# Attention: GpSimd's sums of probabilities in halves of 512 queries; linear attention: denominators four chunks at a time

## The chip, the cores and the metric

The kernel runs on one core of one Trainium2 chip. The time is device microseconds of one execution; the time before is the median of three runs. The profile is that of one further execution. Of TensorE's two clock levels, 1.2 and 2.4 GHz, the profile tells by the granted share which one holds.

## What is computed

Two layers on one image of 512 channels by 64x64 pixels (N = 4096 pixels), all in fp32. Layer 0 is group norm, softmax attention over all pixels with 16 heads of 32 channels, an output product and the residual. Layer 1 is ReLU linear attention over the channels and over a 5x5 depthwise convolution of them, a product, batch norm and the residual. Cut to what matters here:

```python
# layer 0
attn = softmax(einsum('bhnd,bhmd->bhnm', q, k) * scale, axis=-1)   # 16 heads, 4096 x 4096 each
out = einsum('bhnm,bhmd->bhnd', attn, v)
out = (conv1x1(out, wo, bo) + q_in) / sqrt(2)
# layer 1
qkv = einsum('oc,bchw->bohw', w_qkv, x)                            # 3 * 512 channels
qkv_ms = concatenate([qkv, aggreg(qkv, w_dw, w_pw)], axis=1)       # aggreg: 5x5 depthwise, then 8x8 mixes
q, k, v = relu(q), relu(k), v                                      # 64 heads of 8 channels, each part
vk = einsum('bhdn,bhen->bhde', concat([v, 1]), k)
out = einsum('bhde,bhen->bhdn', vk, q)
out = out[:, :, :-1] / (out[:, :, -1:] + 1e-15)                    # numerator / denominator
out = batch_norm(einsum('oc,bchw->bohw', w_proj, out)) + residual
```

## The kernel before

Five stages follow each other, with a barrier between them: `stage_qkv`, `stage_attention`, `stage_output`, `stage_linear`, `stage_project`. The change touches the second, the fourth and the fifth.

**Attention.** A unit is one head and 1024 queries; there are 64. Within a unit the 4096 keys come in 32 steps of 128 keys, two steps make a pair, eight steps an octet, so that there are 256 octets in all. The work of every engine is written out by hand. In an octet TensorE makes 16 products of scores into three PSUM banks (`b_pscore`, L643), 16 products for the maxima of a later unit into a ring of four banks (`b_pmax`, L630), the products with v (`b_pout`, L656) after every second pair, and after the last pair the denominators of the octet before (L666), which wait for GpSimd to have finished that octet. ScalarE takes exp of the scores into `b_prob` (L779), a ring of 16 steps, two octets. VectorE reduces each bank of maxima (L806). The ring frees a bank only when it has been read, so TensorE's next product of maxima waits for VectorE.

The denominators need the probabilities summed over the keys. Part of that sum is taken by adding the eight steps of an octet, [128, 1024] each, into two accumulators of `b_sums`: GpSimd adds steps 0, 1, 2, 3 into the first (L606 once, L612 twice), VectorE adds steps 4 and 5 into the second (L825), and GpSimd adds steps 6 and 7 onto that (L612 twice). So GpSimd has five adds an octet, each waiting for the one before it (`pool_added`), the fourth for VectorE's add as well (`dve_added`). Before the first it waits for the denominators of the octet two back, before each for the exps. ScalarE may write a step again when GpSimd is done with the octet two back.

**Linear attention.** Four groups of 128 channels have three tiles each, in the roles K, V, Q. A tile is eight chunks of 512 pixels, and one step of the program takes one chunk. In a step TensorE makes the 1x1 product of the chunk (L1253), the accumulation of v against k for pieces of V (L1313), the posts of the pieces of the convolution ("x"), a mix where there is one, and the posts of the plain pieces ("c"). After the eighth step comes a burst of 400 small products, which makes the convolution of chunks 4 to 7 of that tile (L1269). Chunks 0 to 3 are convolved by VectorE, 25 operations on [128, 2048] in a chain (L1439, L1442), and mixed by one product per chunk with the block diagonal `d_bd` (L1280), in the last four steps of the next tile. The post of a K or V piece is four transposes (L1301). The post of a Q piece is a numerator, [128, 512] by `d_num_w` (L1294), and a denominator, [16, 512] by `d_den_w` (L1296), three steps after the piece (`LAG`). ScalarE reads the 1x1 products twice (L1352, L1354), the pieces of the burst in four reads of 32 partitions (L1361), a mix in one read (L1367), and each post (L1377 to L1396). The next burst waits until ScalarE has read all x pieces of the tile before:

```python
pe.wait_ge(built, T + 1)
pe.wait_ge(c_read, (T + 1) * CHUNKS)
if T:
    pe.wait_ge(x_read, T * CHUNKS)
```

**Projection.** The numerators and denominators went to DRAM. `stage_project` loads the denominators, inverts them on VectorE chunk by chunk (L1586), stores the inverses, loads them again spread over eight rows each (L1521), multiplies (L1594), and makes the product (L1549). In front of the first product stand the load of the denominators, one inversion, its store, and the spread loads.

## Time and profile before

| | before |
|---|---|
| median of 3 runs | 5265.98 us (5260.36 to 5267.3) |
| the profiled execution | 5261.72 us |
| its span | 5259.9 us, 100067 instructions |
| TensorE busy | 4970.8 us (95%) |
| TensorE weight loads busy | 2650.2 us (50%) |
| VectorE busy | 4297.0 us (82%) |
| ScalarE busy | 2902.8 us (55%) |
| GpSimd busy | 3101.7 us (59%) |
| mean granted TensorE clock | 0.981 of 2.4 GHz |
| GpSimd's adds (L606, L612) | 1280, 2440.0 + 612.7 us |
| VectorE's adds (L825) | 256, 789.0 us, mean 3082 ns |

PE is TensorE's products and PEld its weight loads, DVE is VectorE, ACT ScalarE, POOL GpSimd, SP the engine that issues the transfers; a q behind a name is the engine's sequencer. The span runs from the first to the last instruction; the execution's own time is 1.8 us longer. Times in the rows below count from the start of the span. A product of fp32 operands has two records in the trace, one of the "x" counts there being twice the number of products.

### The profile page before, as it was taken

What the parts mean: (1) busy time and instruction counts of PE and PEld (TensorE: products, weight loads), DVE (VectorE), ACT (ScalarE), POOL (GpSimd) and SP (SyncE); (2) the same over time, 40 slices, a digit from 0 to 9 for tenths busy, and PEclk for the clock granted to TensorE, in tenths of its full rate; (3) what the DMA queues carried; (4) which work ended last, traced back from release to release, by engine and by line L of the source; (5) the groups of instructions that cost most, each with busy time, mean ns of one, the idle gap of its engine ahead of it and who ended that gap; (6) DMA issues with size and microseconds to landing.
All of it is one profiled execution on the core that took longest, in us unless ns stands there. A gap on an engine that the chain in (4) does not pass through costs nothing. (4 is left out here: it accounts for less than half of the span.)

```text
span 5259.9 us, 100067 instructions
## 1 busy us (share of the span) xinstructions
PE 4970.8 (95%) x32432; PEld 2650.2 (50%) x32432; DVE 4297.0 (82%) x5145; ACT 2902.8 (55%) x5349; POOL 3101.7 (59%) x1336
## 2 busy tenths in 40 slices
PE   7989999999999999999999999999978999999797
PEld 6854444444444444444444444444435555555343
DVE  4359999999999999999999999999946878678533
ACT  2216666666666666666666666666641443443302
POOL 0008888888888888888888888888840000000000
PEclk9979999999999999999999999999989999999998
DMA  4330000100001010010100101011031010000254
GB/s 155 128 101 12 24 17 24 28 13 24 17 24 28 14 27 14 24 29 12 29 12 24 29 12 29 12 27 61 22 126 38 16 34 16 31 25 23 94 155 155
DMA packets 103338, 221.24 MB, mean 42 GB/s; under 512 B 13776, under 2 KB 23120, under 8 KB 100176
## 3 DMA queue, kind: packets, MB, share of 16 engines
q1 hardware_dynamic: 102864, 215.00, 13.0%
q8 instruction: 288, 4.72, 0.4%
q14 instruction: 186, 1.52, 0.1%
HBM read 132.64 MB, written 81.79 MB: 41 GB/s over the span
## 5 line engine op out<-in xcount | busy, mean ns | idle before, releaser
L612 POOL TENSOR_TENSOR b_sums<-b_sums,b_prob 128x1024 f32<-128x1024 f32 x1024 | 2440.0, 2383 | 432.5 <-DVE b_sums L825 284.7
L806 DVE TENSOR_REDUCE b_mx<-b_pmax 128x1 f32<-128x512 f32 x4096 | 2504.8, 679 | 213.7 <-PE b_pmax L630 211.8
L779 ACT ACTIVATE b_prob<-b_pscore 128x512 f32<-128x512 f32 x4096 | 2174.2, 610 | 483.1 <-PE b_pscore L643 476.0
L630 PE MATMUL b_pmax<-b_kst,b_qst 96*128 96x512 f32 x4096 | 1808.3, 445 | 107.1 <-DVE b_mx L806 91.2
L643 PE MATMUL b_pscore<-b_qst,b_kst 98*128 98x512 f32 x4096 | 1636.8, 400 | 16.1 <-DMA b_qst<-b_mlow 11.8
L630 PEld LDWEIGHTS b_pmax<-b_kst,b_qst 96*128 96x128 f32 x4096 | 781.9, 191 | 1012.1 <-DVE b_mx L806 667.1
L656 PE MATMUL b_pout<-b_prob,b_vst 128*32 128x512 f32 x8192 | 991.9, 602 | 0.0
L643 PEld LDWEIGHTS b_pscore<-b_qst,b_kst 98*128 98x128 f32 x4096 | 780.5, 191 | 154.4 <-ACT b_prob L779 25.0
L606 POOL TENSOR_TENSOR b_sums<-b_prob 128x1024 f32<-128x1024 f32 x256 | 612.7, 2393 | 390.6 <-ACT b_prob L779 386.2
L825 DVE TENSOR_TENSOR b_sums<-b_prob 128x1024 f32<-128x1024 f32 x256 | 789.0, 3082 | 43.0 <-ACT b_prob L779 43.0
L1442 DVE SCALAR_TENSOR_TENSOR d_dsum<-d_ypad,d_dw,d_dsum 128x2048 f32<-128x2048 f32 x288 | 681.9, 2368 | 10.2
L656 PEld LDWEIGHTS b_pout<-b_prob,b_vst 128*32 128x32 f32 x8192 | 214.5, 109 | 487.4 <-issue 283.1
L745 ACT ACTIVATE b_outd<-b_pmax 128x512 f32<-128x512 f32 x256 | 153.2, 598 | 554.8 <-PE b_pmax L666 424.1
L1225 POOL TENSOR_TENSOR d_num_w<-d_vks,d_mask 128x128 f32<-128x128 f32 x8 | 3.6, 456 | 762.6 <-ACT d_vks L1403 762.6
L1253 PE MATMUL d_pmain<-v_tok,d_w 128*128 128x512 f32 x768 | 351.7, 601 | 17.7 <-DVE d_tv_x L1426 11.0
L1269 PE MATMUL d_pdw<-d_ypad,d_wtap 32*32 32x512 f32 x9600 | 312.9, 599 | 3.2 <-ACT d_piece_x L1367 2.4
L1361 ACT ACTIVATE d_piece_x<-d_pdw 32x512 f32<-32x512 f32 x192 | 113.0, 589 | 310.4 <-PE d_pdw L1269 307.8
L666 PE MATMUL b_pmax<-b_sums,b_ones 128*1 128x512 f32 x2048 | 266.9, 593 | 2.8 <-POOL b_sums L612 2.8
L1269 PEld LDWEIGHTS d_pdw<-d_ypad,d_wtap 32*32 32x32 f32 x9600 | 214.1, 103 | 96.4 <-issue 18.3
L1549 PE MATMUL f_ps<-f_num,f_w 128*128 128x512 f32 x512 | 223.0, 599 | 35.6 <-DVE f_num L1594 35.6
L1253 PEld LDWEIGHTS d_pmain<-v_tok,d_w 128*128 128x128 f32 x768 | 138.8, 191 | 185.4 <-issue 175.3
L1439 DVE TENSOR_SCALAR d_dsum<-d_ypad,d_dw 128x2048 f32<-128x2048 f32 x12 | 15.4, 1287 | 217.6 <-ACT d_piece_c L1354 217.6
(159 smaller groups left out, 2422.3 us busy)
## 6 DMA issues: line engine op xcount, KB each, us to landing
b_kst<-scratch_kh SPq DMA_DIRECT2D x32, 512.0 KB, 10.6
b_qst<-scratch_qh SPq DMA_DIRECT2D x128, 128.0 KB, 2.9
scratch_att<-b_outn SPq DMA_DIRECT2D x128, 128.0 KB
scratch_num<-d_num SPq DMA_DIRECT2D x64, 256.0 KB, 2.0
f_num<-scratch_num SPq DMA_DIRECT2D x8, 2048.0 KB, 10.1
f_rden<-scratch_rden SPq DMA_DIRECT2D x64, 256.0 KB, 9.5
v_tok<-in_x SPq DMA_DIRECT2D x8, 1024.0 KB, 12.7
scratch_qh<-a_high SPq DMA_DIRECT2D x8, 1024.0 KB, 4.2
```

What stands on the lines that cost most here:

```text
L606: pool.tensor_tensor(a_, p[:, 0, :], p[:, 1, :], ALU.add).then_inc(pool_added, 1)
L612: pool.tensor_tensor(acc, acc, p[:, step, :], ALU.add).then_inc(pool_added, 1)
L630: pe.matmul(pmax[bank][:], qst[0:SUMS, b, t * P:(t + 1) * P], kst[0:SUMS, par, j * BANK:(j + 1) * BANK], start=True, stop=True).then_inc(m ...
L643: pe.matmul(pscore[score_bank(hs)][:], kst[0:FULL, par, kt * P:(kt + 1) * P], qst[0:FULL, b, at], start=True, stop=True).then_inc(scored, 1)
L656: mm = pe.matmul(pout[row:row + HD, :], vst[:, par, kt, :], prob[:, kt % PBUF, half * BANK:(half + 1) * BANK], start=(pair == 0), stop=(pa ...
L666: mm = pe.matmul(pmax[bank][row:row + 1, :], ones[:], sums[:, o % 2, s, half * BANK:(half + 1) * BANK], start=True, stop=True)
L779: act.activation(prob[:, kt % PBUF, half * BANK:(half + 1) * BANK], pscore[score_bank(hs)][:], ACT.Exp, scale=SCALE).then_inc(exped, 1)
L806: dve.tensor_reduce(mx[:, b, t, j:j + 1], pmax[bank][:], AX.X, ALU.max).then_inc(max_read, 1)
L825: dve.tensor_tensor(sums[:, b, 1, :], prob[:, b * OCT + 4, :], prob[:, b * OCT + 5, :], ALU.add).then_inc(dve_added, 1)
L1253: mm = pe.matmul(pmain[:], w[:, b, k, :], x1[:, k, n * BANK:(n + 1) * BANK], start=(k == 0), stop=(k == KC - 1))
L1269: mm = pe.matmul(pdw[r][c * BLK:(c + 1) * BLK, :].rearrange("p (r c) -> p r c", c=IMG), wtap[rows, b, tap, :], ypad[rows, b, y:y + ROWS, d ...
L1442: add = dve.scalar_tensor_tensor(acc, src, dw[:, b, tap:tap + 1], acc, ALU.mult, ALU.add)
```

## The change

In the attention each of GpSimd's five adds of an octet becomes two, the first for queries 0 to 511, the second for 512 to 1023. Each half waits for the same half of the add before, so for the add two back in the order, and for the half of the exps that it reads. VectorE's add stays whole. `CREDIT`, what the counters start from, goes from 8 to 16.

In the linear stage the denominators of four consecutive Q chunks (a quad) are made by four products of 32 columns each, into the four quarters of one bank, after the fourth of them; one read of [128, 512] by ScalarE takes them over. VectorE inverts a quad in place, ahead of its chain for a tile, and SP stores the inverse straight where the projection reads it. The mixes of a tile are made all at once, in the tile's fifth step, by 16 products of 32x32 (`bdq`) instead of four of 128x128, and land as those of the burst do, so that ScalarE reads each mixed piece in four reads of 32 partitions. `d_bd` and its build on GpSimd go. The posts of Q come two steps after the piece rather than three, and the rings of pieces have six places rather than four. The projection has no inversion, no load of denominators and no store of inverses.

```diff
-CREDIT = 8
+CREDIT = 16
...
-                pool.wait_ge(exped, done((g * OCT + 2) * 2))
-                pool.tensor_tensor(a_, p[:, 0, :], p[:, 1, :], ALU.add).then_inc(pool_added, 1)
-                for n, (acc, step) in enumerate(((a_, 2), (a_, 3), (b_, 6), (b_, 7))):
-                    pool.wait_ge(pool_added, done(g * ADDS + n + 1))
-                    pool.wait_ge(exped, done((g * OCT + step + 1) * 2))
-                    if n == 2:
-                        pool.wait_ge(dve_added, done(g + 1))
-                    pool.tensor_tensor(acc, acc, p[:, step, :], ALU.add).then_inc(pool_added, 1)
+                for n, (acc, first, step) in enumerate(((a_, 0, 1), (a_, None, 2), (a_, None, 3), (b_, None, 6), (b_, None, 7))):
+                    for half in range(2):
+                        at = slice(half * BANK, (half + 1) * BANK)
+                        if first is None:
+
+                            pool.wait_ge(pool_added, done(g * ADDS + 2 * (n - 1) + half + 1))
+                        pool.wait_ge(exped, done((g * OCT + step) * 2 + half + 1))
+                        if n == 3 and half == 0:
+                            pool.wait_ge(dve_added, done(g + 1))
+                        pool.tensor_tensor(acc[:, at], acc[:, at] if first is None else p[:, first, at],
+                                           p[:, step, at], ALU.add).then_inc(pool_added, 1)
...
-    LAG = {K: 1, V: 1, Q: 3}
-    RING = 4
+    LAG = {K: 1, V: 1, Q: 2}
+    RING = 6
     OUT_RING = 4
+    QUAD = 4
...
+            def store_quad(kind, i):
+                q, at = quad_number[kind, i], part_of(kind)
+                row = (at * GROUPS + group_of(i)) * HPG
+                sp.wait_ge(inverted, q + 1)
+                for c in range(QUAD):
+                    n = chunk_of(kind, i - QUAD + 1 + c)
+                    sp.dma_start(scr.rden[row:row + HPG, n * BANK:(n + 1) * BANK],
+                                 den[c * BLK:c * BLK + HPG, q % 2, :]).then_inc(den_stored[q % 2], 16)
...
-            def mix(i):
-                T, n = i // CHUNKS, chunk_of("x", i)
-                if n == 0:
-                    pe.wait_ge(dlink, (T + 1) * TAPN)
-
-                    pe.wait_ge(x_read, T * CHUNKS + SUPER)
-                pe.matmul(pdw[n][:], bd[:, T % 2, :], dsum[:, T % 2, n * BANK:(n + 1) * BANK],
-                          start=True, stop=True).then_inc(l_done, 1)
+            def mix(T):
+                b = T % 2
+                pe.wait_ge(dlink, (T + 1) * TAPN)
+
+                pe.wait_ge(x_read, T * CHUNKS + SUPER)
+                for r in range(4):
+                    rows = slice(r * BLK, (r + 1) * BLK)
+                    for c in range(ALONE):
+                        mm = pe.matmul(pdw[r][c * BLK:(c + 1) * BLK, :], bdq[rows, b, :],
+                                       dsum[rows, b, c * BANK:(c + 1) * BANK], start=True, stop=True)
+                mm.then_inc(l_done, 1)
...
-                    free(number[kind, i, "den"])
-                    pe.matmul(ppost[1][0:HPG, :], den_w[:, at, :], mine, start=True, stop=True).then_inc(post_done, 1)
+                    if i % QUAD == QUAD - 1:
+                        free(number[kind, i, "den"])
+                        for c in range(QUAD):
+                            mm = pe.matmul(ppost[1][c * BLK:(c + 1) * BLK, :], den_w[:, at, :],
+                                           piece[kind][:, (i - QUAD + 1 + c) % RING, :], start=True, stop=True)
+                        mm.then_inc(post_done, 1)
...
             def read_conv5(i):
-                c = i % CHUNKS
-                act.wait_ge(burst_done, i // CHUNKS + 1)
+                c = i % SUPER
+                if i % CHUNKS < SUPER:
+                    act.wait_ge(burst_done, i // CHUNKS + 1)
+                else:
+                    act.wait_ge(l_done, i // CHUNKS + 1)
                 out = slot("x", i)
                 for r in range(4):
                     last = act.activation(out[r * BLK:(r + 1) * BLK, :], pdw[r][c * BLK:(c + 1) * BLK, :], func(i))
                 last.then_inc(x_read, 1)
...
+            def invert(kind, i):
+                dve.wait_ge(post_read, number[kind, i, "den"] + 1)
+                at = den[:, quad_number[kind, i] % 2, :]
+                dve.reciprocal(at, at).then_inc(inverted, 1)
+
             for T in range(TILES):
                 b = T % 2
+                for p in quads_before[T]:
+                    invert(*p)
...
-            invert(0)
-            invert(1)
             divide(0, 0)
             for n in range(CHUNKS):
-                if n + 2 < CHUNKS:
-                    invert(n + 2)
```

How the rows of an engine move is seen best in its own program. GpSimd in the attention, one octet; REGISTER_ALU and ISA rows are its sequencer's. Before:

```order
L612 TENSOR_TENSOR b_sums<-b_sums,b_prob 128x1024 [waits b_exped]
L608 REGISTER_ALU
L609 ISA [waits b_pool_added]
L611 REGISTER_ALU [waits b_exped]
L612 TENSOR_TENSOR b_sums<-b_sums,b_prob 128x1024 [waits b_dve_added]
L608 REGISTER_ALU
L609 ISA [waits b_pool_added]
L612 TENSOR_TENSOR b_sums<-b_sums,b_prob 128x1024 [waits b_exped]
```

and in the change:

```order
L615 TENSOR_TENSOR b_sums<-b_sums,b_prob 128x512 [waits b_exped]
L611 REGISTER_ALU
L612 ISA [waits b_pool_added]
L614 REGISTER_ALU [waits b_exped]
L615 TENSOR_TENSOR b_sums<-b_sums,b_prob 128x512 [waits b_dve_added]
L611 REGISTER_ALU
L612 REGISTER_ALU [waits b_pool_added]
L615 TENSOR_TENSOR b_sums<-b_sums,b_prob 128x512 [waits b_exped]
```

An add on 1024 has become two on 512; only the first half of the fourth add waits for VectorE.

TensorE in the linear stage, the last two steps of a K tile up to its burst (`d_pmain` is the 1x1 product, `d_ppost` a post, `d_pdw` a mix or the burst). Before:

```order
L1253 MATMUL d_pmain<-v_tok,d_w 128x512 x4
L1294 MATMUL d_ppost<-d_piece_x,d_num_w 128x512
L1296 MATMUL d_ppost<-d_piece_x,d_den_w 16x512
L1280 MATMUL d_pdw<-d_dsum,d_bd 128x512
L1301 MATMUL d_ppost<-d_ident,d_piece_c 128x128 x4
L1253 MATMUL d_pmain<-v_tok,d_w 128x512 x4
L1294 MATMUL d_ppost<-d_piece_x,d_num_w 128x512
L1296 MATMUL d_ppost<-d_piece_x,d_den_w 16x512
L1280 MATMUL d_pdw<-d_dsum,d_bd 128x512
L1301 MATMUL d_ppost<-d_ident,d_piece_c 128x128 x4
L1269 MATMUL d_pdw<-d_ypad,d_wtap 32x512 x400
```

and in the change:

```order
L1320 MATMUL d_pdw<-d_dsum,d_bdq 32x512 x16
L1346 MATMUL d_ppost<-d_ident,d_piece_c 128x128 x4
L1291 MATMUL d_pmain<-v_tok,d_w 128x512 x4
L1335 MATMUL d_ppost<-d_piece_x,d_num_w 128x512
L1339 MATMUL d_ppost<-d_piece_x,d_den_w 32x512 x4
L1346 MATMUL d_ppost<-d_ident,d_piece_c 128x128 x4
L1291 MATMUL d_pmain<-v_tok,d_w 128x512 x4
L1335 MATMUL d_ppost<-d_piece_x,d_num_w 128x512
L1346 MATMUL d_ppost<-d_ident,d_piece_c 128x128 x4
L1291 MATMUL d_pmain<-v_tok,d_w 128x512 x4
L1335 MATMUL d_ppost<-d_piece_x,d_num_w 128x512
L1346 MATMUL d_ppost<-d_ident,d_piece_c 128x128 x4
```

The burst follows behind the last of these rows. A step without a quad has lost its denominator, and the last three steps their mix.

ScalarE at the same place, the last step of the K tile. Before:

```order
L1352 ACTIVATE d_ypad<-d_pmain 128x8x64 [waits d_c_done]
L1354 ACTIVATE d_piece_c<-d_pmain 128x512 [waits d_post_done]
L1377 ACTIVATE d_num<-d_ppost 128x512 [waits d_stored0,d_post_done]
L1379 ACTIVATE d_den<-d_ppost 16x512 [waits d_post_done]
L1367 ACTIVATE d_piece_x<-d_pdw 128x512 [waits d_post_done,d_l_done]
L1389 ACTIVATE d_tk<-d_ppost 128x512 [waits d_post_done]
```

and in the change:

```order
L1397 ACTIVATE d_ypad<-d_pmain 128x8x64 [waits d_c_done]
L1399 ACTIVATE d_piece_c<-d_pmain 128x512 [waits d_post_done]
L1420 ACTIVATE d_num<-d_ppost 128x512 [waits d_stored1,d_post_done]
L1409 ACTIVATE d_piece_x<-d_pdw 32x512 [waits d_post_done,d_l_done]
L1409 ACTIVATE d_piece_x<-d_pdw 32x512 x3
L1436 ACTIVATE d_tk<-d_ppost 128x512 [waits d_post_done]
```

The last mixed piece, for which the burst waits, is now four reads.

## Rows read from the trace of the kernel before

**Rows 1.** Busy time by engine: attention, one octet of it, the linear stage.

```profile
core 0: us, PE busy (x) PEld busy (x) DVE busy (x) ACT busy (x) POOL busy (x), PEclk, DMA share, GB/s
383.00:3872.00 3489.00, 3380.43 (x18421) 1692.01 (x18419) 3227.39 (x4406) 2366.22 (x4495) 3047.15 (x1280) 1.00 0.08 22
1804.20:1817.74 13.54, 13.00 (x72) 6.54 (x72) 12.92 (x17) 9.61 (x18) 11.85 (x6) 1.00 0.16 51
4013.00:4973.00 960.00, 931.73 (x11744) 516.17 (x11744) 702.40 (x306) 390.80 (x696) 54.37 (x52) 1.00 0.08 26
```

**Rows 2.** Instructions in order of time: GpSimd, that octet (start, us, ...).

```profile
1804.20 2.39 POOL L606 TENSOR_TENSOR b_sums<-b_prob 128x1024 f32<-128x1024 f32 x1
1806.77 2.38 POOL L612 TENSOR_TENSOR b_sums<-b_sums,b_prob 128x1024 f32<-128x1024 f32 x1 [0.17 <-POOL b_sums L606]
1809.32 2.37 POOL L612 TENSOR_TENSOR b_sums<-b_sums,b_prob 128x1024 f32<-128x1024 f32 x1 [0.17 <-POOL b_sums L612]
1812.86 2.37 POOL L612 TENSOR_TENSOR b_sums<-b_sums,b_prob 128x1024 f32<-128x1024 f32 x1 [1.16 <-DVE b_sums L825]
1815.40 2.38 POOL L612 TENSOR_TENSOR b_sums<-b_sums,b_prob 128x1024 f32<-128x1024 f32 x1 [0.17 <-ACT b_prob L779]
1817.74 2.39 POOL L606 TENSOR_TENSOR b_sums<-b_prob 128x1024 f32<-128x1024 f32 x1
```

**Rows 3.** The same view, VectorE, the same octet.

```profile
1809.44 3.34 DVE L825 TENSOR_TENSOR b_sums<-b_prob 128x1024 f32<-128x1024 f32 x1
...
1818.30 4.88 DVE L806 TENSOR_REDUCE b_mx<-b_pmax 128x1 f32<-128x512 f32 x8 [0.73 <-PE b_pmax L630]
```

**Rows 4.** Instructions of line L606: min/median/max ns, first and last start.

```profile
L606 POOL TENSOR_TENSOR b_sums<-b_prob x256: 2352/2392/2417, 385.7 to 3857.3; 128x1024 f32<-128x1024 f32 x128
```

**Rows 5.** In order of time: GpSimd in the last unit of the attention.

```profile
3817.21 2.38 POOL L606 TENSOR_TENSOR b_sums<-b_prob 128x1024 f32<-128x1024 f32 x1
3819.77 3.12 POOL L612 TENSOR_TENSOR b_sums<-b_sums,b_prob 128x1024 f32<-128x1024 f32 x1 [0.17 <-POOL b_sums L606]
...
3830.54 2.38 POOL L606 TENSOR_TENSOR b_sums<-b_prob 128x1024 f32<-128x1024 f32 x1
```

**Rows 6.** The same view, VectorE in that unit.

```profile
3819.43 1.24 DVE L825 TENSOR_TENSOR b_sums<-b_prob 128x1024 f32<-128x1024 f32 x1 [9.66 <-ACT b_prob L779]
```

**Rows 7.** In order of time: GpSimd's narrow operations at the linear stage's start.

```profile
4015.73 0.46 POOL L1211 TENSOR_TENSOR d_bd<-d_pw,d_mask 128x128 f32<-128x128 f32 x1 [145.04 <-DMA d_pw<-in_pw_all]
4016.14 0.25 POOL L1212 TENSOR_TENSOR d_bdq<-d_pw,d_maskq 128x32 f32<-128x32 f32 x1
```

**Rows 8.** In order of time: TensorE, end of a K tile's last step.

```profile
4518.94 1.03 PE L1296 MATMUL d_ppost<-d_piece_x,d_den_w 128*16 128x512 f32 x2
4519.90 1.12 PE L1280 MATMUL d_pdw<-d_dsum,d_bd 128*128 128x512 f32 x2
4520.87 0.60 PE L1301 MATMUL d_ppost<-d_ident,d_piece_c 128*128 128x128 f32 x4
4521.81 1.15 PE L1269 MATMUL d_pdw<-d_ypad,d_wtap 32*32 32x512 f32 x32 [0.34 <-ACT d_piece_x L1367]
```

**Rows 9.** The same view, TensorE, the denominators of an octet in the attention.

```profile
1809.78 1.04 PE L666 MATMUL b_pmax<-b_sums,b_ones 128*1 128x512 f32 x8
```

**Rows 10.** The same view, ScalarE, the K tile's last step.

```profile
4519.16 0.60 ACT L1377 ACTIVATE d_num<-d_ppost 128x512 f32<-128x512 f32 x1
```

**Rows 11.** The costliest groups of the page (busy us, mean ns | idle before).

```profile
L1269 PE MATMUL d_pdw<-d_ypad,d_wtap 32*32 32x512 f32 x9600 | 312.9, 599 | 3.2 <-ACT d_piece_x L1367 2.4 <-ACT d_piece_c L1354 0.8
L1361 ACT ACTIVATE d_piece_x<-d_pdw 32x512 f32<-32x512 f32 x192 | 113.0, 589 | 310.4 <-PE d_pdw L1269 307.8
L1586 DVE RECIPROCAL f_proj<-f_proj 128x512 f32<-128x512 f32 x8 | 26.7, 3342 | 34.2 <-DMA f_proj<-scratch_den 34.2
```

**Rows 12.** In order of time: issues of the spread loads ahead of the first division.

```profile
4989.92 6.91 SPq L1521 DMA_DIRECT2D f_rden<-scratch_rden  x8
```

**Rows 13.** The chain that ended last, up to the projection's first product.

```profile
4995.84 7.31 DMA f_rden<-scratch_rden
...
5005.60 4.63 PE f_ps L1549 x5
```

More of the change, by code:

```diff
@@ L1095, in stage_linear, with inverted_before @@
                     latest[bank] = n
-    final = {(kind, i): number[kind, i, "den" if role_of(i) == Q else "tr"] for kind, i in PIECES}
+    final = {(kind, i): number[kind, i // QUAD * QUAD + QUAD - 1, "den"] if role_of(i) == Q
+             else number[kind, i, "tr"] for kind, i in PIECES}
     v_order = [p for s in range(STEPS) for p in times_at[s]]
     v_number = {p: n for n, p in enumerate(v_order)}
-    q_order = sorted((p for p in PIECES if role_of(p[1]) == Q), key=lambda p: number[(*p, "den")])
+    q_order = sorted((p for p in PIECES if role_of(p[1]) == Q), key=lambda p: number[(*p, "num")])
     q_number = {p: n for n, p in enumerate(q_order)}
+    quads = [p for p in q_order if p[1] % QUAD == QUAD - 1]
+    quad_number = {p: n for n, p in enumerate(quads)}
+    def inverted_before(kind, i):
+        return min(main_step(kind, i) // CHUNKS + 1, TILES)
+    quads_before = {T: [p for p in quads if inverted_before(*p) == T] for T in range(TILES + 1)}
+    quads_after = {T * CHUNKS + ALONE: quads_before[T] for T in range(TILES)}
+    quads_after[TILES * CHUNKS + ALONE] = [p for p in quads_before[TILES] if p[0] == "c"]
+    quads_after[STEPS] = [p for p in quads_before[TILES] if p[0] == "x"]
     def group_of(i):
@@ L1158, in stage_linear @@
         stored = [sem(f"d_stored{i}") for i in range(OUT_RING)]
+        den_stored = [sem(f"d_den_stored{i}") for i in range(2)]
+        inverted = sem("d_inverted")
         block = ctx.enter_context(nc.Block())
@@ L1193, in _ @@
                     load(T + 1)
+                for p in quads_after.get(s, ()):
+                    store_quad(*p)
                 for kind in "xc":
@@ L1197, in _ @@
                             store(kind, i)
+            for p in quads_after[STEPS]:
+                store_quad(*p)
             for r in range(OUT_RING):
-                sp.wait_ge(stored[r], len(range(r, len(q_order), OUT_RING)) * 32)
+                sp.wait_ge(stored[r], len(range(r, len(q_order), OUT_RING)) * 16)
+            for r in range(2):
+                sp.wait_ge(den_stored[r], len(range(r, len(quads), 2)) * 16 * QUAD)
         @block.gpsimd
@@ L1324, in _ @@
                 x = s - CHUNKS
-                if 0 <= x < LAST and x % CHUNKS >= SUPER:
-                    mix(x)
+                if 0 <= x < LAST and x % CHUNKS == SUPER:
+                    mix(x // CHUNKS)
                 for i in posts_at[s]["c"]:
@@ L1443, in _ @@
                     add.then_inc(dlink, 1)
+            for p in quads_before[TILES]:
+                invert(*p)
 def stage_project(nc, wprojT, chan_bn, scr, x1, out):
@@ L1472, in stage_project @@
         ps = [ctx.enter_context(nc.psum_tensor(f"f_ps{i}", [P, BANK], F32)) for i in range(8)]
-        den_in = [sem(f"f_den_in{i}") for i in range(2)]
-        inverted = sem("f_inverted")
-        inv_out = [sem(f"f_inv_out{i}") for i in range(2)]
         w_in = sem("f_w_in")
@@ L1522, in turn @@
                                          .to_broadcast([HPG, GH, BANK])).then_inc(rden_in[part], 16)
-                    if not final:
-                        store_inverse(n + 2, b)
-            store_inverse(0, 0)
-            store_inverse(1, 1)
-            with sp.Fori(0, CHUNKS // 2 - 1) as i:
-                turn(i, False)
-            turn(CHUNKS // 2 - 1, True)
+            with sp.Fori(0, CHUNKS // 2) as i:
+                turn(i)
             for t in range(KC):
```

64 lines of the change are left out of this document (27 added, 37 removed).

## The prediction

> **What bounds the kernel now.** I read the busy times by stage first. The attention is 3489 of 5260 us and the linear stage 960 [rows 1]. In one octet of the attention, 13.54 us, TensorE is busy 13.00 and VectorE 12.92, so that both look like the bound; GpSimd with 11.85 looks free for 1.7 us. The order of time says otherwise. GpSimd's five adds follow each other without a break that it could close [rows 2]: three times 0.17 us for the signal of the add before, which the next one accumulates on, and 1.16 us in front of the fourth, in which VectorE makes its add. At the octet's end the next octet begins at once, 2.34 us after the start of the last add, although its exps have long been there. So GpSimd's loop is 2.57 + 2.55 + 3.54 + 2.54 + 2.34 = 13.54 us, all of it its own work and VectorE's add.
>
> VectorE's add shows how the two are tied [rows 3]. It is issued at 1809.44, just after GpSimd's third add has begun, lasts 3.34 us, and ends at 1812.78, 1.09 us after that add ended at 1811.69. In the last unit, where no maxima are left and VectorE is idle 9.66 us before its add, the add takes 1.24 us [rows 6], and GpSimd's add beside it 3.12 instead of 2.38 [rows 5]. So the two adds exclude each other; whoever comes second waits. The 3.34 us are 2.2 of waiting and 1.1 of work. The same unit shows that GpSimd is the bound: TensorE has half its products to make there, and the octet still takes 3830.54 - 3817.21 = 13.33 us. From the first to the last octet it is (3857.3 - 385.7) / 255 = 13.61 us [rows 4].
>
> TensorE stands still for the rest only in part: VectorE has 0.73 us idle an octet [rows 3], and without the 2.2 us of waiting it would need about 12.92 - 2.2 = 10.7 us. TensorE would need at most its 13.00.
>
> The linear stage is TensorE's: 931.7 of 960 us, at the full clock [rows 1]. The next burst waits 0.34 us for ScalarE's last read of an x piece [rows 8].
>
> **Part 1, halves in the attention.** An unhindered add of 1024 starts 2.34 us before the next one [rows 2]; an unhindered operation on 128 columns 0.41 us before the next one [rows 7]. The line through them has 2.15 ns a column and 0.13 us fixed. The operation on 32 columns lies on it by its length, 0.46 - 0.25 = 0.21 us for 96 columns, 2.2 ns a column [rows 7]. A half then takes 0.41 + 384 x 0.00215 = 1.24 us, ten of them 12.4 us. The 0.17 us gaps go: each half accumulates on the half two back, which ended a whole half ago, and a wait that is satisfied leaves no gap, as the last step from row to row of the octet shows [rows 2]. The ends for a half: 1.17 us if nothing were fixed (half of 2.34), 1.375 if all of the 0.41 were. I take the line, since three widths lie on it.
>
> VectorE's add still takes its turn. Ends of what it costs GpSimd: 0.75 us (3.12 - 2.37, the stretch alone [rows 5]) and 1.16 (the stop now [rows 2]). Between them is what the last unit shows for an add that queues behind VectorE's: the add before ended at 3819.59, this one at 3822.89, 3.30 us later, against 2.34 without VectorE, so 0.96 us. I take 0.96, as the fourth add now can be queued. An octet is then 12.37 + 0.96 and 0.04 for the loop's own instructions, 13.37, plus the 0.07 by which the mean stands over 13.54 now: 13.42 against 13.61, **-50 us** over 256 octets. With the ends of VectorE's add it is -105 and 0.
>
> The Trainium skill, GPSIMD Engine Reference, section 3.1 (Elementwise, side by side), speaks against the halves: it gives 4497 ns for an add of 2048 fp32 columns and names two software hops of dispatch per instruction. With this trace's 2.38 us for 1024, that would put the fixed part at 0.27 us of a length rather than 0.18, an estimate, a half at 1.28 us from start to start, and the attention at +65 us instead of -50. No operation of 2048 columns is in this trace.
>
> VectorE's add becomes shorter, at most 1.2 of waiting and 1.1 of work instead of 3.34, and its reads of maxima and TensorE behind them come earlier. That is worth nothing by itself: TensorE then gets ahead until it meets its wait for `pool_added` in front of the denominators, and stands there for GpSimd. The higher `CREDIT` costs nothing.
>
> **Part 2, the linear stage.** Three tiles (K, V, Q) have 16 Q pieces. 16 denominators at 0.96 us [rows 8] are 15.4; four quads of four products of 32 columns, side by side in the array like the denominators of the attention [rows 9], about 1.0 each, are 4.0: -11.4. Four mixes at 0.97 [rows 8] against 16 products of 32x32, one tap of the burst, 312.9 / 12 / 25 = 1.04 us [rows 11]: -2.8 a tile, -8.5.
>
> Part of it comes back at the burst. ScalarE reads the last mixed piece in four operations of 0.59 [rows 11] that start 0.6 apart. In the K tile it begins the read of the numerator at 4519.16 [rows 10]; the mixed piece follows 0.5 later and ends at about 4522.1, so the burst starts at 4522.2 instead of 4521.81 [rows 8], though TensorE would have been ready at 4521.81 - 0.34 - 0.96 - 0.97 = 4519.5. A wait of 2.7 in place of 0.34, +2.3 a tile, +7. In the other steps ScalarE has two reads of the product, four of the piece and two of posts, 8 x 0.6 = 4.8 us, just under TensorE's step of some 5 us (eight product records, a numerator, a transposition). So 12.9 us less for three tiles. The first tile has neither mixes nor denominators, and the first group no x denominators: about 3.1 groups' worth, **-40 us**, with ends -25 (if ScalarE holds the steps too) and -55 (if the burst's wait were not there).
>
> Behind the last burst eight pieces of four reads on ScalarE, an inversion of 3.34 [rows 11] and four small stores take the place of the posts with denominators: 0 within 3 us. The 16 inversions, 53 us on VectorE, lie in its idle 258 us of the stage [rows 1], ahead of the chain of a tile; if they made it late, the mix in the next tile's fifth step would wait. GpSimd's saved operation is hidden. SP has 64 small stores as before, now behind an inversion; the numerators' stores queue behind them, with four buffers of slack.
>
> **Part 3, the projection.** From the stage's start at 4973 to its first product at 5005.60 [rows 13] are 32 us. Now: start and the loads of weights and numerators about 3.5, eight issues 6.9 [rows 12], landing 7.3 and division 2.4 [rows 13]: 20 us. The weights' 2 MB fly beside them now, for which I add 1 to 2: **-11 us** (-5 to -15). The later inversions there were beside TensorE's work.
>
> **Sum.** -50 - 40 - 11 = -101 us on the profiled execution's 5261.7 is 5160.7; the median of the runs stands 4.3 higher. I say 5162.
>
> **Rivals.**
> *VectorE's add is kept out.* With halves queued back to back, GpSimd might take the port each time, until it stops for `dve_added`. Then that stop costs 1.16 again, the octet is 12.37 + 0.04 + 1.16 = 13.57, the attention stays as it is: 5211. Against it: in the last unit VectorE's add went in between two adds of GpSimd [rows 5, 6]; but there the next one came 0.17 us late, so the trace has no queued pair. 13%.
> *Halves are dearer than the line says; this one ends slower.* Place: the start of each of the 2560 half adds. 0.01 us more in each is 25.6 us. At 1.276 us a half all gains are gone, beyond 1.28 the kernel is over 0.2% slower; at 1.30 it is 5162 + 154, 5316. For it: the fixed part rests on two narrow operations with other operands. Against: three widths agree to 0.05 ns a column. 10%. By section 3.1 of the Trainium skill's GPSIMD Engine Reference it would be 5162 + 115, an estimate.
> *ScalarE becomes the bound of the linear stage.* Its 4.8 us a step have only 0.2 of room, and with a quad's read 5.4. If each mixed step waited for it, the linear gain would be near 0: 5200. 9%.
> *More in the attention.* If a half takes 1.20 or VectorE's add costs less, the octet falls until TensorE's 13.00 hold it: 0.4 us less, 5060. 8%.
> The change does what it says in the program; of its effect, that VectorE's add gets shorter without any gain in time is the first rival.
>
> **How the numbers follow.** The forecast has 60%, its own range is 5120 to 5200. The range that holds 8 of 10 takes in the first and third rival and the near part of the second: 5110 to 5235. Within 0.2% (10.5 us, about what a measurement can tell from no change) are parts of the second rival and of combinations. Faster 0.86, same 0.05, slower 0.09.
>
> **What would show it.** Right: GpSimd's halves 1.24 us from start to start without gaps; octets of 13.4 us; VectorE's add at 1.2 to 2.4 us; TensorE waiting for GpSimd before the denominators; bursts waiting 2 to 3 us for `d_piece_x`; the projection's first product some 20 us after the stage's start. Wrong: halves at 1.28 or more, a gap of 1.16 before the fourth pair, waits on `d_piece_x` within steps, or a mix that waits for `d_dsum`.

## The result and the profile after

Over 19 runs each the change takes 5255.7 us (5248.87 to 5268.57), the kernel before 5265.98 us (5260.36 to 5272.21). The ratio is 0.9984, with a 95% interval of 0.9977 to 0.9991. By the medians it is 10 us less and by the ratio 8, clear of the noise but within the 0.2% that the prediction called no change. The forecast was 5162, the range began at 5110 and ended at 5235; the prediction was wrong.

By stage, from the two profiled executions (spans 5259.9 and 5256.2 us, so 4 us apart and not 10):

| stretch | forecast | measured |
|---|---|---|
| first half add to the end of the attention | -50 | +18 |
| end of the attention to the first burst | 0 | +1 |
| first to last burst of the linear stage | -40 | -24 |
| last burst to the projection's first product | -11 (0 for the posts behind the burst, -11 for the projection) | +4 |
| first product to the end | 0 | -2 |

The attention first. GpSimd in order of time (start us, duration us, engine, line, operation, out<-in, count, idle before), then VectorE in the same octet:

```profile
1808.81 2.54 POOL L615 TENSOR_TENSOR b_sums<-b_prob 128x512 f32<-128x512 f32 x2
1811.29 5.01 POOL L615 TENSOR_TENSOR b_sums<-b_sums,b_prob 128x512 f32<-128x512 f32 x4
1817.47 5.00 POOL L615 TENSOR_TENSOR b_sums<-b_sums,b_prob 128x512 f32<-128x512 f32 x4 [1.16 <-DVE b_sums L829]
1822.42 2.54 POOL L615 TENSOR_TENSOR b_sums<-b_prob 128x512 f32<-128x512 f32 x2
```

```profile
1813.98 3.42 DVE L829 TENSOR_TENSOR b_sums<-b_prob 128x1024 f32<-128x1024 f32 x1
```

The halves came as forecast: two of them start 2.48 us before the third, 1.24 each, and the gaps of 0.17 us are gone. The stop of 1.16 us [rows 2] is still there, now ahead of the seventh half. VectorE's add is issued at 1813.98, in the third of four halves that follow each other. It ends at 1817.40, which is 1.10 us after the last of the four (1811.29 + 5.01 = 1816.30), so the fourth half went ahead of it, though it began about a microsecond after the add was issued. Then it did its 1.1 us, just as before, when it ended 1.09 us after GpSimd's third add. The octet is 13.61 us here against 13.54.

It is plainest in the last unit, where VectorE has no maxima to reduce and comes early. VectorE and then GpSimd in order of time:

```profile
3863.22 6.37 DVE L829 TENSOR_TENSOR b_sums<-b_prob 128x1024 f32<-128x1024 f32 x1 [11.98 <-ACT b_prob L783]
```

```profile
3863.51 5.00 POOL L615 TENSOR_TENSOR b_sums<-b_sums,b_prob 128x512 f32<-128x512 f32 x4
3869.67 4.96 POOL L615 TENSOR_TENSOR b_sums<-b_sums,b_prob 128x512 f32<-128x512 f32 x4 [1.16 <-ACT b_prob L783]
```

The add is issued before any of the four halves begins, and all four go ahead of it. It ends at 3869.59, 1.08 us after the last of them (3868.51): 6.37 us for what took 1.24 in the same unit before [rows 6]. (The releaser named for the stop of 1.16 us is an exp; by the times it is VectorE's add, which ends 0.08 us before the next half begins.)

The page's groups of costliest instructions (busy us, mean ns | idle before, the largest releaser) say the same of all 256 octets. VectorE's add takes 3186 ns where the group of line L825 had 3082, and GpSimd stands 248.5 us for it:

```profile
L615 POOL TENSOR_TENSOR b_sums<-b_sums,b_prob 128x512 f32<-128x512 f32 x2048 | 2563.0, 1284 | 303.1 <-DVE b_sums L829 248.5
L829 DVE TENSOR_TENSOR b_sums<-b_prob 128x1024 f32<-128x1024 f32 x256 | 815.6, 3186 | 33.3 <-ACT b_prob L783 33.3
L1307 PE MATMUL d_pdw<-d_ypad,d_wtap 32*32 32x512 f32 x9600 | 318.6, 610 | 26.7 <-ACT d_piece_x L1409 25.8
```

First and last start of the halves (the last is a second half, so the last octet begins 1.24 us earlier):

```profile
L615 POOL TENSOR_TENSOR b_sums<-b_prob x512: 1270/1288/1319, 384.7 to 3875.8; 128x512 f32<-128x512 f32 x171
```

(3874.6 - 384.7) / 255 = 13.69 us an octet against 13.61 [rows 4], +0.07 x 256 = +18 us.

The linear stage. TensorE at the end of the same K tile as in [rows 8], in order of time:

```profile
4520.57 1.08 PE L1335 MATMUL d_ppost<-d_piece_x,d_num_w 128*128 128x512 f32 x2
4522.49 0.63 PE L1346 MATMUL d_ppost<-d_ident,d_piece_c 128*128 128x128 f32 x4 [0.84 <-ACT d_num L1420]
4522.95 3.60 PE L1291 MATMUL d_pmain<-v_tok,d_w 128*128 128x512 f32 x8
4526.39 1.02 PE L1335 MATMUL d_ppost<-d_piece_x,d_num_w 128*128 128x512 f32 x2
4528.31 0.63 PE L1346 MATMUL d_ppost<-d_ident,d_piece_c 128*128 128x128 f32 x4 [0.90 <-ACT d_num L1420]
4530.74 1.86 PE L1307 MATMUL d_pdw<-d_ypad,d_wtap 32*32 32x512 f32 x45 [1.80 <-ACT d_piece_x L1409]
```

In these steps the denominators and mixes are gone. But the transpositions of the c piece write the PSUM bank in which the x piece's numerator stands, and now they come right behind it: 0.84 to 0.90 us until ScalarE has read that numerator. Denominator and mix used to fill this time. And the burst waits 1.80 us for the last read of the mixed piece; ahead of the bursts that end a V tile's and a Q tile's steps it is 2.77 and 2.34 us. Together 25.8 us of idle time, in the L1307 group above, against 2.4 [rows 11].

Something else came with these waits. Two bursts of 400 equal products each, in stretches of time (columns as in [rows 1], PEclk the granted share of 2.4 GHz):

```profile
4149.44:4176.98 27.54, 27.54 (x801) 20.35 (x801) 27.11 (x13) 0.48 (x1) 0.00 (x0) 0.94 0.01 4
4225.80:4251.88 26.08, 26.08 (x801) 17.93 (x801) 25.69 (x12) 0.48 (x1) 0.00 (x0) 1.00 0.04 14
```

In the first, which followed a wait of 2.77 us, the clock was at 1.2 GHz for a part of the burst, in its first microseconds, and it took 1.5 us longer. That happened at three bursts of twelve (27.54, 28.81, 27.55 us), 5.7 us in all. The kernel before has no such burst.

Behind the last burst, ScalarE in order of time:

```profile
4938.91 2.39 ACT L1409 ACTIVATE d_piece_x<-d_pdw 32x512 f32<-32x512 f32 x4
4943.83 0.60 ACT L1420 ACTIVATE d_num<-d_ppost 128x512 f32<-128x512 f32 x1 [2.53 <-PE d_ppost L1335]
```

then GpSimd, and the product of TensorE that waits for it:

```profile
4937.99 1.45 POOL L1262 TENSOR_TENSOR d_num_w<-d_vks,d_mask 128x128 f32<-128x128 f32 x1 [66.64 <-ACT d_vks L1450]
4939.42 2.36 POOL L1263 TENSOR_SCALAR d_den_w<-d_hmask,d_vks 128x16 f32<-128x16 f32 x1
```

```profile
4941.88 1.91 PE L1335 MATMUL d_ppost<-d_piece_x,d_num_w 128*128 128x512 f32 x2 [4.11 <-POOL d_den_w L1263]
```

In the projection, the issues of the spread loads [rows 12], and from the chain that ended last the landing of the last of them:

```profile
4978.46 8.36 SPq L1566 DMA_DIRECT2D f_rden<-scratch_rden  x8
```

```profile
4986.28 14.87 DMA f_rden<-scratch_rden
```

The landing took 14.87 us where it took 7.31 before [rows 13].

The whole tail is in two rows, from the end of the last burst to the projection's first product (columns as in [rows 1]), before and after:

```profile
4937.28:5005.60 68.32, 28.05 (x73) 8.17 (x73) 18.18 (x8) 25.12 (x44) 0.76 (x2) 0.77 0.54 178
```

```profile
4931.66:5003.61 71.95, 24.23 (x97) 7.03 (x97) 27.55 (x11) 27.06 (x47) 3.80 (x2) 0.62 0.50 156
```

TensorE has less work here than before, 24.2 us instead of 28.1, and a lower mean clock, 0.62 instead of 0.77; GpSimd's two operations took 3.80 us instead of 0.76, while VectorE worked on its last chain, and TensorE stood 4.11 us for them; in the kernel before it did not wait for them. The stretch is 3.6 us longer.

### The profile page after: what moved, and what is told of

Its sections match the earlier page's. It is cut to its first block and busy times, and to the rows that moved or that the text cites. A ratio compares the mean times of both kernels' runs of the same rounds, so it can differ in the third digit from the quotient of the medians.

```text
span 5256.2 us, 104342 instructions
## 1 busy us (share of the span) xinstructions
PE 4911.4 (93%) x32720; PEld 2641.2 (50%) x32720; DVE 4348.5 (83%) x5154; ACT 2967.8 (56%) x5445; POOL 3239.7 (62%) x2604
## 5 line engine op out<-in xcount | busy, mean ns | idle before, releaser
L615 POOL TENSOR_TENSOR b_sums<-b_sums,b_prob 128x512 f32<-128x512 f32 x2048 | 2563.0, 1284 | 303.1 <-DVE b_sums L829 248.5
L615 POOL TENSOR_TENSOR b_sums<-b_prob 128x512 f32<-128x512 f32 x512 | 649.1, 1289 | 388.7 <-ACT b_prob L783 384.2
L829 DVE TENSOR_TENSOR b_sums<-b_prob 128x1024 f32<-128x1024 f32 x256 | 815.6, 3186 | 33.3 <-ACT b_prob L783 33.3
L1409 ACT ACTIVATE d_piece_x<-d_pdw 32x512 f32<-32x512 f32 x384 | 226.3, 589 | 326.5 <-PE d_pdw L1307 313.4
L1307 PE MATMUL d_pdw<-d_ypad,d_wtap 32*32 32x512 f32 x9600 | 318.6, 610 | 26.7 <-ACT d_piece_x L1409 25.8
L1307 PEld LDWEIGHTS d_pdw<-d_ypad,d_wtap 32*32 32x32 f32 x9600 | 224.0, 103 | 115.6 <-issue 46.1
L1589 PEld LDWEIGHTS f_ps<-f_num,f_w 128*128 128x128 f32 x512 | 97.8, 191 | 159.8 <-issue 159.8
```

Source lines behind the costliest of these rows:

```text
L615: pool.tensor_tensor(acc[:, at], acc[:, at] if first is None else p[:, first, at], p[:, step, at], ALU.add).then_inc(pool_added, 1)
L829: dve.tensor_tensor(sums[:, b, 1, :], prob[:, b * OCT + 4, :], prob[:, b * OCT + 5, :], ALU.add).then_inc(dve_added, 1)
L1307: mm = pe.matmul(pdw[r][c * BLK:(c + 1) * BLK, :].rearrange("p (r c) -> p r c", c=IMG), wtap[rows, b, tap, :], ypad[rows, b, y:y + ROWS, d ...
L1589: mm = pe.matmul(ps[b * KC + t][:], w[:, m, t * P:(t + 1) * P], num[:, b, m, :], start=(m == 0), stop=(m == MS - 1))
```

## The experiments

Each was timed beside the kernel before on the same chip, whose median there was 5263.4 to 5264.7 us. My theory after the result: GpSimd's queued halves keep VectorE's add out until GpSimd has nothing to start (the first rival of the prediction), and in the linear stage the waits for ScalarE eat part of the saving.

**lin_only and att_only: each part alone.** The first takes the change's linear stage and projection and leaves the attention as before; the second is the kernel before with this edit:

```diff
-CREDIT = 8
+CREDIT = 16
...
-                pool.tensor_tensor(a_, p[:, 0, :], p[:, 1, :], ALU.add).then_inc(pool_added, 1)
-                for n, (acc, step) in enumerate(((a_, 2), (a_, 3), (b_, 6), (b_, 7))):
+                for n, (acc, first, step) in enumerate(((a_, 0, 1), (a_, None, 2), (a_, None, 3), (b_, None, 6), (b_, None, 7))):
+                    for half in range(2):
...
```

> The linear stage and the projection of the change with the attention of before. Theory (the two parts are independent, and the halves cost time because VectorE's add is kept out until GpSimd stops for it): the attention's octets go back from 13.69 to 13.61 us, so 18 us less than the whole change, 5266 - 10 - 18 = about 5238. Rival (the attention's loss comes from something in common, such as CREDIT or the code's length): as the whole change, 5255.

> Before, with the halves in the attention and CREDIT alone. Theory: GpSimd's halves are 1.24 us apart without a gap, the port is never free until the stop for VectorE's add before the seventh half, the octet is ten halves and 1.2 us, 13.69; the kernel stands at 5266 + 18 = 5284. Rival (the halves help and the linear stage loses): below 5266.

lin_only: 5239.15 us, ratio 0.9951 (0.9937 to 0.9964). att_only: 5280.78 us, ratio 1.003 (1.0018 to 1.0043). The linear part saves 25.5 us, the halves cost 16.1, together -9.4, and the whole change has -10.3: the parts are independent and `CREDIT` or the code's length has no share that shows. In att_only GpSimd stands 255.9 us for VectorE's add.

**att_gap: one gap of 0.16 us.** In att_only the sixth half waits for the half just before it instead of the one two back. Nothing else changes:

```diff
-                            pool.wait_ge(pool_added, done(g * ADDS + 2 * (n - 1) + half + 1))
+                            late = 1 if (n, half) == (2, 1) else 0
+                            pool.wait_ge(pool_added, done(g * ADDS + 2 * (n - 1) + half + 1 + late))
```

> As att_only, but the second half of the third add (the sixth of an octet's ten) waits for the half just before it, so that GpSimd is without an instruction at the port for 0.17 us there. Theory (VectorE's add gets in only where no half is queued): it gets in at this gap, 1.2 us earlier than at the stop; it is then about 1.2 us shorter, the stop before the seventh half goes, the octet is some 13.45 us, 0.23 less than with the halves alone, 5284 - 59 = 5225. Rival (VectorE is kept out by something else, such as the order of arrival): the gap adds 0.17 us an octet, 5284 + 44 = 5328.

5224.32 us, ratio 0.9927 (0.9913 to 0.994): an added wait makes att_only 56 us faster. GpSimd and VectorE in order of time:

```profile
1800.16 2.54 POOL L617 TENSOR_TENSOR b_sums<-b_prob 128x512 f32<-128x512 f32 x2
1802.64 3.78 POOL L617 TENSOR_TENSOR b_sums<-b_sums,b_prob 128x512 f32<-128x512 f32 x3
1806.58 7.03 POOL L617 TENSOR_TENSOR b_sums<-b_sums,b_prob 128x512 f32<-128x512 f32 x5 [0.16 <-POOL b_sums L617]
1813.65 2.52 POOL L617 TENSOR_TENSOR b_sums<-b_prob 128x512 f32<-128x512 f32 x2
```

```profile
1804.41 3.10 DVE L831 TENSOR_TENSOR b_sums<-b_prob 128x1024 f32<-128x1024 f32 x1
```

GpSimd's fifth half ends at 1802.64 + 3.78 = 1806.42. VectorE's add, issued two us earlier, goes in there and ends at 1807.51, 1.09 us later. The sixth half begins its record at 1806.58 and stretches: the five take 7.03 us where four took 5.01, so 2.02 for the first. The stop for `dve_added` is gone, and the octet is 13.49 us from 1800.16 to 1813.65. With the last unit of the change this shows the mechanism: VectorE gets its turn at a moment at which GpSimd has no half ready, and not before. It is so in nearly every octet: in the change's trace 244 of the 256 adds were issued during the fifth half and ended 1.1 us after the sixth, in att_gap's 234 were issued during the fourth and ended 1.1 us after the fifth.

The Trainium skill, SBUF — State Buffer, section "Who interferes with whom", says that a VectorE instruction with two SBUF inputs contends with a GpSimd instruction that reads SBUF, for a port pair under an exclusive lock, and that "Issue order, not op shape, decides who blocks." The exclusion agrees with the rows. The order does not: in the change's last unit VectorE's add was issued at 3863.22 and still stood behind four halves, the first of which began at 3863.51. The measurement decides.

**att_reduce and att_reduce_halves: an operation that is not shut out.** The same section says that a VectorE instruction with at most one SBUF input, outside certain fast modes, does not contend with GpSimd. VectorE's sum of steps 4 and 5 can be written that way, as a reduction over a view with the step innermost, on the kernel before and on att_only:

```diff
-                dve.tensor_tensor(sums[:, b, 1, :], prob[:, b * OCT + 4, :], prob[:, b * OCT + 5, :],
-                                  ALU.add).then_inc(dve_added, 1)
+                dve.tensor_reduce(sums[:, b, 1, :], prob[:, b * OCT + 4:b * OCT + 6, :].rearrange("p s q -> p q s"),
+                                  AX.X, ALU.add).then_inc(dve_added, 1)
```

> The kernel before, whole adds on GpSimd; VectorE's add of two steps is a reduction over a view of both with the step innermost, one SBUF input instead of two. If it is the add with two SBUF inputs that excludes GpSimd's, then VectorE needs 2.2 to 2.4 us, all of it work, GpSimd has no stop of 1.16 us ahead of its fourth add, and its octet is 12.5 us by its own work; TensorE's 13.00 us or VectorE then bound the octet at 12.9 to 13.1: 5265 - 256 x 0.6 = 5110 (5085 to 5140). Rival, any VectorE operation of this length on SBUF shuts out GpSimd: the reduction lasts over 3 us or GpSimd's adds stretch, and the time is 5265 or more (up to 5400).

> The same reduction with GpSimd's adds in halves. If the queued halves kept VectorE's add out only because it had two SBUF inputs, there is no stop of GpSimd before the seventh half, the octet of GpSimd's own work is 12.4 us, and the bound is TensorE's or VectorE's as in the run before: within 10 us of it. If halves do harm by themselves too, it is slower than that by over 15 us.

att_reduce: 5067.22 us, ratio 0.9626 (0.9613 to 0.964). att_reduce_halves: 5071.24 us, ratio 0.9635 (0.9622 to 0.9648). The first lies 18 us under the range expected, for a reason seen below. GpSimd and VectorE in order of time:

```profile
1805.18 2.39 POOL L606 TENSOR_TENSOR b_sums<-b_prob 128x1024 f32<-128x1024 f32 x1
1807.74 2.38 POOL L612 TENSOR_TENSOR b_sums<-b_sums,b_prob 128x1024 f32<-128x1024 f32 x1 [0.17 <-POOL b_sums L606]
1810.30 2.37 POOL L612 TENSOR_TENSOR b_sums<-b_sums,b_prob 128x1024 f32<-128x1024 f32 x1 [0.17 <-POOL b_sums L612]
1812.92 2.40 POOL L612 TENSOR_TENSOR b_sums<-b_sums,b_prob 128x1024 f32<-128x1024 f32 x1 [0.25 <-DVE b_sums L825]
...
1817.82 2.38 POOL L606 TENSOR_TENSOR b_sums<-b_prob 128x1024 f32<-128x1024 f32 x1
```

```profile
1810.36 2.33 DVE L825 TENSOR_REDUCE b_sums<-b_prob 128x1024 f32<-128x2048 f32 x1
```

The reduction is twice the work of the undisturbed add, 2.33 us instead of 1.24 [rows 6]. But it runs beside GpSimd's third add, neither stretches (2.37 as without it), and the stop falls from 1.16 to 0.25 us. The reduction stands behind the same waits and writes the same half of `b_sums` as the add did, so neither a wait of the program nor the shared tile was what kept the add out. All engines in the attention as a whole and in that octet (columns as in [rows 1]):

```profile
385.00:3676.00 3291.00, 3269.40 (x18407) 1729.87 (x18405) 3031.54 (x4403) 2284.66 (x4490) 3045.71 (x1280) 1.00 0.09 24
1805.18:1817.82 12.64, 12.64 (x73) 6.82 (x74) 11.91 (x17) 8.61 (x17) 11.87 (x5) 1.00 0.01 3
```

TensorE is now busy 12.64 of 12.64 us and 99% of the attention. Its 13.00 us [rows 1], which the prediction and this expectation took for its need, held 0.36 us that merely looked busy. GpSimd's own loop is close behind, four adds 2.56 us apart and 2.34 for the last, 12.58, so this octet alone does not tell the two apart. That the halves, ten of 1.24 us, gain nothing (4 us slower, with ranges that overlap) speaks for TensorE as the bound.

**lin_oldmix: quads of denominators, but the mixes of before.** In lin_only the 128x128 product with `d_bd` comes back, one a step for each piece, and read once; for room the ring of numerators has three places instead of four:

```diff
-                for r in range(4):
-                    rows = slice(r * BLK, (r + 1) * BLK)
-                    for c in range(ALONE):
-                        mm = pe.matmul(pdw[r][c * BLK:(c + 1) * BLK, :], bdq[rows, b, :],
-                                       dsum[rows, b, c * BANK:(c + 1) * BANK], start=True, stop=True)
-                mm.then_inc(l_done, 1)
...
+                pe.matmul(pdw[n][:], bd[:, T % 2, :], dsum[:, T % 2, n * BANK:(n + 1) * BANK],
+                          start=True, stop=True).then_inc(l_done, 1)
...
-    OUT_RING = 4
+    OUT_RING = 3
```

> As lin_only, with the mixes of before: four products of 128x128, one a step, each read once by ScalarE; the ring of numerators has three places instead of four, for room. Theory (the 16 small products save 2.4 to 2.8 us a tile on TensorE and the four reads give 1.5 to 2.4 of it back in front of the burst): the bursts wait 0.4 instead of 1.8 to 2.8 us, the mixes cost 2.4 more, together within 10 us of lin_only over eleven tiles, and the tail behind the last burst is about 6 us shorter, for its reads. Rival (the new mixes are worth their full saving): 25 us slower than lin_only.

5226.79 us, ratio 0.9929 (0.9915 to 0.9942), 12 us faster than lin_only. The stretch from first to last burst falls from 826.6 to 816.5 us, and the one behind the last burst to the projection's first product from 70.7 to 66.6. The expectation had them within 10 us of each other, its rival 25 us the other way. As the change orders ScalarE's reads, the small products save TensorE 2.8 us a tile and cost more than that in waits, in the clock and in the tail; how much lies with the products, how much with their number of reads or with the smaller ring, this run alone does not divide. The row of the burst products, with 313 us busy as before and hardly any wait:

```profile
L1304 PE MATMUL d_pdw<-d_ypad,d_wtap 32*32 32x512 f32 x9600 | 313.1, 599 | 2.5 <-ACT d_piece_x L1406 1.4
```

**lin_early and lin_early_bank: the reads in another place.** In lin_only ScalarE reads the mixed pieces, all but the tile's first, at the step's start; then also the c transpositions of K go to the other bank:

```diff
-                if 0 <= x < LAST and x % CHUNKS < SUPER:
+                if 0 <= x < LAST and x % CHUNKS != SUPER:
                     read_conv5(x)
...
-                if 0 <= x < LAST and x % CHUNKS >= SUPER:
+                if 0 <= x < LAST and x % CHUNKS == SUPER:
                     read_conv5(x)
```

```diff
+    def tr_bank(kind, i):
+        return 1 if kind == "x" or role_of(i) == K else 0
...
-                    out = ppost[1 if kind == "x" else 0]
+                    out = ppost[tr_bank(kind, i)]
```

> Kernel with before's attention and the change's linear stage and projection, in which ScalarE reads a mixed piece (all but the tile's first) at its step's start, ahead of the two reads of the step's product, instead of behind them; the tile's first mixed piece stays behind. If TensorE's wait at the burst (2.35 us in the K tile, 2.77 in the V tile, 1.80 in the Q tile) comes from the place of the last piece's read in ScalarE's order, that wait falls to 0.3 to 0.8 us, the granted clock does not fall behind the bursts, and the time is 5239 - 25 = 5214 (5207 to 5222). Rival, ScalarE's amount of work holds the steps: the wait moves to another place of the step, and the time stays within 6 us of 5239.

> As the one before, and in the K tile the transposition of a c piece goes to the other PSUM bank than the numerator of the x piece ahead of it. If the step's time that did not go with the denominators is TensorE's wait of about 0.9 us for ScalarE's read of that numerator (four steps of a K tile), the time is 3.6 x 3 = 10 us under the one before: 5204 (5198 to 5210), and the stretch from the first to the last burst is shorter by as much. Rival, ScalarE holds the steps in any order: within 3 us of the one before.

(The expectation exchanged two waits: 2.35 us is the Q tile's, 1.80 the K tile's.) lin_early: 5218.95 us, ratio 0.9916 (0.9903 to 0.993), 20 us under lin_only. The waits at the bursts are gone, and all bursts take 26.1 us:

```profile
L1302 PE MATMUL d_pdw<-d_ypad,d_wtap 32*32 32x512 f32 x9600 | 313.1, 599 | 0.8 <-ACT d_piece_c L1394 0.8
```

The stretch from first to last burst is 806.5 us, 20.1 less. lin_early_bank: 5216.03 us, ratio 0.9907 (0.9892 to 0.9922); that stretch is 797.6, another 8.8 less, near the 10 expected. The time fell by 3 only, with ranges that overlap. It lies outside the range expected, and by the time alone the rival would stand. The profiled run reached the first burst 5.4 us later, up to which the program is the same; so the 8.8 us are shown in the stretch of one execution and not in the time. In a step of the K tile without a quad TensorE goes through, with a quad it waits for the read of the denominators, which stand in the same bank now (0.81 and 1.96 us, two steps a K tile):

```profile
4687.00 1.02 PE L1333 MATMUL d_ppost<-d_piece_x,d_num_w 128*128 128x512 f32 x2
4687.86 0.60 PE L1344 MATMUL d_ppost<-d_ident,d_piece_c 128*128 128x128 f32 x4
...
4706.68 0.63 PE L1344 MATMUL d_ppost<-d_ident,d_piece_c 128*128 128x128 f32 x4 [1.96 <-ACT d_den L1424]
```

So with the number of ScalarE's reads unchanged, their order alone removed the wait at the burst, and the other bank the waits behind the numerator.

**best_early and best_oldmix: the parts together.** The reduction with whole adds on GpSimd, and lin_early_bank's or lin_oldmix's linear stage (the latter also with the c transpositions of K in the other bank).

> The reduction in the attention with whole adds on GpSimd (5067 by itself), and the change's linear stage and projection with the mixed pieces read early and the c transpositions of K in the other bank (5216 by itself, 47 us under the kernel before). If the two parts are independent: 5067 - 47 = 5020 (5012 to 5028).

> The same attention, and the linear stage with quads of denominators but the old mixes (one product of 128x128 and one read a piece; 5227 by itself, 38 us under the kernel before), now also with the c transpositions of K in the other bank. If those waits for ScalarE's read of the numerator (8 us in all with the old mixes) go: 5067 - 38 - 6 = 5023 (5015 to 5031), and the stretch from the last burst to the projection's first product stays some 6 us shorter than in the run before, which has four reads a piece.

best_early: 5020.37 us (5017.92 to 5024.07), ratio 0.9537 (0.9524 to 0.955). best_oldmix: 5027.24 us, ratio 0.9556 (0.9543 to 0.9569). Both in their ranges: the two stages add up. The tail behind the last burst was 72.6 us in best_early, with four reads a piece, and 64.5 in best_oldmix, with one, but there the stretch from first to last burst took 10 us more. best_early is 244 us under the kernel before, and 235 under the change.

## Why the prediction was wrong

**The bound was right.** GpSimd's loop and VectorE's add in it set the octet. Where the exclusion went away, 196 us went (att_reduce). A slip in the sum is small beside what follows: 5160.7 and 4.3 are 5165, not 5162.

**The size of a half was right.** 1.24 us from start to start, a length of 1.28 to 1.29, over 2560 halves, so the second rival falls. The prediction's estimate of 1.28 us from start to start, from the 4497 ns that the Trainium skill gives for 2048 columns (GPSIMD Engine Reference, section 3.1), is not borne out; no run here has an add of 2048 columns.

**The step that failed** is "The 0.17 us gaps go", put together with "VectorE's add still takes its turn" and "I take 0.96, as the fourth add now can be queued". The 0.96 came from the last unit, where VectorE's add got in between two adds of GpSimd. There the next add came 0.17 us late. Those gaps were VectorE's way in, and the change removes them. I had named this under the first rival and given it 13%; by its mechanism the stop of 1.16 us stays, and it did. The sum of an octet as it turned out: ten halves of 1.24 us are 12.40 where five adds of 2.34 were 11.70, +0.70; the three gaps saved are (2.57 + 2.55 + 2.54) - 3 x 2.34 = 0.64; and the stop costs the 1.20 it cost before (3.54 - 2.34 [rows 2]), in place of the 0.96 put in. That is +0.06, and from the first to the last octet +0.07, so +18 us instead of -50. The rival's own octet, 13.57, was 0.04 short of the 13.61 seen, as it took the stop at 1.16; by its own octet the attention would have been 8 us longer, where it called it unchanged. att_gap puts one gap back and gets -40 on the kernel before, near the forecast's -50; that is what the turn-taking would have been worth.

**The linear stage: right in its terms, short of one.** The wait at the burst was forecast at +7 for three tiles; it is 1.80 + 2.77 + 2.34 = 6.9 against 0.34 + 0.34 + 0 before, +6.2. Without lowered clock three tiles take 74.68 + 74.87 + 75.55 = 225.1 us against 77.00 + 78.28 + 78.82 = 234.1, so -9.0, forecast -12.9. What was left out: the removed denominator and mix covered TensorE's wait for ScalarE's read of the numerator, 0.9 us in four steps of a K tile. I put them into the sum as pure savings and did not name the work whose cover they were. In three tiles they are worth 3.5 us of the 3.9 missing; a fifth such wait of 0.90 us stands in the V tile. A second term not in the sum is the clock, +5.7 us at three bursts. ScalarE did not hold the steps, and the third rival falls.

**The tail and the projection.** "0 within 3 us" behind the last burst and -11 for the projection were +8 and -5. From the end of the last burst to the stage's start it is 44.2 us instead of 36.0, from there to the first product 27.7 instead of 32.3. Against the forecast's 21 us the start took 2.6 us of 3.5, the division 2.3 of 2.4 and the eight issues 8.36 instead of 6.9. The term that failed is the last landing, 14.87 us where 7.3 and 1 to 2 for the weights were put in. It took 13.7 to 14.9 us in every run with the change's projection. The loads of the weights and of the numerators, 2 MB each, now are under way just ahead of and beside it, and the DMA engines' mean busy share is 0.96 or more up to the landing; that this is the reason was not tried apart. Of the +8 behind the burst, some 5 go with the four reads a piece: from the last burst to the projection's first transfer it is 44.4 us in lin_only and 39.6 in lin_oldmix (46.5 and 38.2 in best_early and best_oldmix). How the rest divides between TensorE's wait of 4.11 us for GpSimd's two slow operations, the last inversion and the clock was not tried apart.

**Left open.** Why the clock fell at some bursts and not at others with the same wait ahead of them: in the change at two of 2.77 us and one of 2.34, in lin_only at two of 2.76 and one of 1.79, out of eleven each. And whether one gap at another place in the octet would be worth more than the one that att_gap tried.

## What to carry to other kernels

Where two engines exclude each other, a chain of waits on one may be what lets the other in: before closing gaps, look which operation of the other engine starts in them. Better than arranging the turns is an operation that needs none, even at twice its length. And of each product taken out, ask which read it gave time to.

## What the runs showed of the hardware

Queued GpSimd adds follow each other without VectorE's waiting add getting in, four in a row in the last unit; 0.16 us without one that is ready suffices (att_gap). GpSimd's half add costs 1.24 us from start to start against 2.34 for the whole, so the fixed part is 2 x 1.24 - 2.34 = 0.14 us. A reduction of 2048 elements out of one SBUF view took 2.33 us beside a running GpSimd add and slowed nothing. And TensorE, after waits of 1.8 to 2.8 us ahead of a burst, ran a part of it at 1.2 GHz in three cases of eleven, both in the change and in lin_only, and the burst took 1.5 to 2.7 us longer; with waits of at most 0.8 us ahead of it (lin_early) it never did.
